# Zero rows up to 128 for two small products, and one matmul of 80 columns for both one-hot halves

### What is the reference?

```python
# layer 0: aggregation with a mean over incoming edges
msg = feat[src] * eweight
agg = jax.ops.segment_sum(msg, dst, num_segments=n)
deg = jax.ops.segment_sum(jnp.ones(...), dst, num_segments=n)
h_neigh = agg / jnp.maximum(deg, 1.0)[:, None]
x = x + (concat([h_neigh, feat]) @ W.T + b)
# layer 0: experts
h = relu(einsum('td,edh->teh', x_flat, W1) + b1)      # 8 experts, 512 hidden
y = einsum('teh,ehd->ted', h, W2) + b2
out = einsum('ted,te->td', y, combine)                # combine: gate weights
# layer 1: relu projection, squares summed over edges, root; experts with gelu, 256 hidden
```

### Which lines change?

`spread`, `b2s` and `cT` become 128 partitions high, filled with zeros once at the start; the spread and bias products then run over all 128 rows. In the first layer's sums the high half of the gathered rows is multiplied with both halves of the one-hot matrix in one matmul of 80 columns, so a group takes 16 such products (8 of 80 columns, 8 of 40) and 4 counting products in place of 24 and 4, all of 40 columns. The result of a group has five blocks of 40 columns in `psE` where it had three, `psE` holds two groups of the first layer where it held four, and VectorE adds the second halves of the two feature blocks in an operation of its own.

```diff
-        spread = sb("spread", [3 * NX, NX, P], BF16)
+        spread = sb("spread", [P, NX, P], BF16)
...
-        b2s = [sb(f"b2s{i}", [CP * NX, D], BF16) for i in range(2)]
+        b2s = [sb(f"b2s{i}", [P, D], BF16) for i in range(2)]
...
-        cT = [sb(f"cT{i}", [CP * NX, T], BF16) for i in range(2)]
+        cT = [sb(f"cT{i}", [P, T], BF16) for i in range(2)]
...
+                self.cols, self.EB = (5, 1)[i], (2, 8)[i]
...
-                assert len(gs) <= 4
+                assert len(gs) <= l.EB
...
-                    o = q * l.parts * W
+                    o = (g % l.EB) * l.cols * W
                     if l.i == 0:
                         for h in range(KD):
+                            u = o + 2 * h * W
                             for k in range(SUB):
-                                for m, (x, y) in enumerate(PARTS):
-                                    c = x * D + h * P
-                                    mm(psE[:, o + h * W:o + (h + 1) * W], l.ring[:, r, k, c:c + P],
-                                       ohw0[:, q, k, y, :], start=(k == 0 and m == 0),
-                                       stop=(k == SUB - 1 and m == 2))
+                                hi, lo = (l.ring[:, r, k, x * D + h * P:x * D + (h + 1) * P] for x in range(2))
+                                mm(psE[:, u:u + 2 * W], hi, ohw0[:, q, k, :, :].rearrange("p c n -> p (c n)"),
+                                   start=(k == 0), stop=False)
+                                mm(psE[:, u:u + W], lo, ohw0[:, q, k, 0, :], start=False, stop=(k == SUB - 1))
                         for k in range(SUB):
-                            last = mm(psE[:, o + 2 * W:o + 3 * W], ones_h[:, :], oh0[:, q, k, :],
+                            last = mm(psE[:, o + 4 * W:o + 5 * W], ones_h[:, :], oh0[:, q, k, :],
                                       start=(k == 0), stop=(k == SUB - 1))
...
-                mm(psC[:, 0:l.TT[t]], spread[:, e, :], cT[t % 2][0:3 * NX, 0:l.TT[t]], start=True, stop=True)\
+                mm(psC[:, 0:l.TT[t]], spread[:, e, :], cT[t % 2][:, 0:l.TT[t]], start=True, stop=True)\
                     .then_inc(l.spread_ready, 1)
...
             dve.memset(ones_h[:, :], 1.0)
+            for zeros in (spread[:, :, :], b2s[0][:, :], b2s[1][:, :], cT[0][:, :], cT[1][:, :]):
+                link(dve.memset(zeros, 0.0))
...
+                    o = (g % l.EB) * l.cols * W
+                    ps = psE[:, o:o + l.cols * W].rearrange("p (k n) -> p k n", k=l.cols)
                     v = acc[:, 0:l.parts, bass.ds(regs[g], W)]
-                    o = (g % l.OB) * l.parts * W
-                    ps = psE[:, o:o + l.parts * W].rearrange("p (k n) -> p k n", k=l.parts)
+                    if l.i == 0:
+                        v2 = acc[:, 0:KD, bass.ds(regs[g], W)]
+                        link(tt_(v2, v2, ps[:, 1:4:2, :], ALU.add))
+                        ps = ps[:, 0:5:2, :]
                     tt_(v, v, ps, ALU.add).then_inc(l.window_added, 1)
```

More of the change, by code:

```diff
@@ L968, in _ @@
             dve.tensor_copy(ident_h[:, :], ident[:, :])
-            link(dve.tensor_copy(spread[:, :, :].rearrange("k e p -> k (e p)"), spread_f))
+            link(dve.tensor_copy(spread[0:3 * NX, :, :].rearrange("k e p -> k (e p)"), spread_f))
             dve.sem_inc(s_ready, 1)
@@ L1014, in scales @@
                 dve.wait_ge(l.b2_loaded, 16 * CP)
-                bb, n = b2s[l.i][:, :], CP * NX
+                bb, n = b2s[l.i][0:CP * NX, :], CP * NX
                 link(ts_(b2f, b2f, l.s_w2[0:n, :], None, ALU.mult))
@@ L1461, in weights_copied @@
                 act.wait_ge(l.combT_summed, u + 1)
-                f(cT[u % 2][:, 0:l.TT[u]].rearrange("k (s p) -> k s p", p=P), cps[0:CP * NX, 0:l.BT[u], :], ACT.Copy)\
+                f(cT[u % 2][0:CP * NX, 0:l.TT[u]].rearrange("k (s p) -> k s p", p=P), cps[0:CP * NX, 0:l.BT[u], :], ACT.Copy)\
                     .then_inc(l.comb_ready, 1)
```

### What does the profiler show before the change?

How to read it: one execution, slowest core, us unless ns; L and a number is a source line. 1 busy time by engine, 2 the same in 40 slices (tenths; PEclk the granted TensorE clock), 3 DMA queues, 4 the chain that set the end, 5 groups by cost and what they waited for, 6 DMA issues and landing times.

```text
span 2796.9 us, 47418 instructions
## 1 busy us (share of the span) xinstructions
PE 2348.9 (84%) x17989; PEld 1385.7 (50%) x17989; DVE 1766.5 (63%) x4319; ACT 1134.1 (41%) x1835; POOL 1676.3 (60%) x1678
## 2 busy tenths in 40 slices
PE   0137999999999999999999835588888888889997
PEld 0134555555555555555457724445444444444556
DVE  8475777767667777676666634355555655555665
ACT  4023444444444444444546601133333333333466
POOL 3677657566575565654430067777777777777730
PEclk9998999999999999999999955599999999999999
DMA  5633333233332333332220122122222222222210
GB/s 204 248 115 102 104 97 110 90 112 95 93 111 88 101 105 91 116 90 78 72 64 19 59 75 62 52 64 70 69 63 59 71 70 71 67 58 69 65 46 10
DMA packets 115790, 238.02 MB, mean 85 GB/s; under 512 B 30290, under 2 KB 69452, under 8 KB 115044
## 3 DMA queue, kind: packets, MB, share of 16 engines
q0 software_dynamic: 66560, 163.68, 21.1%
q1 hardware_dynamic: 48996, 71.26, 7.4%
HBM read 209.16 MB, written 25.67 MB: 84 GB/s over the span
## 4 chain that ended last, share of the span: by engine, by line
PE 51%; POOL 29%; issue 11%; DVE 5%; DMA 2%; ACT 1%; POOLq 0%; DVEq 0%; SPq 0%; ACTq 0%
POOL ring L592 29%; PE psY L716 19%; PE psH L685 18%; PE psE L667 4%; PE psM L780 3%; PE psC L692 1%; DMA ring<-table,src_s 1%; PE psM L732 1%; PE psM L740 1%; PE psE L671 1%; DVE t0st L907 1%; DVE hid L1280 1%; DVE hsc L1286 1%; PE psE L675 0%; PE psM L727 0%
## 5 line engine op out<-in xcount | busy, mean ns | idle before, releaser
L592 POOL DMA_INDIRECT ring<-table,src_s x1664 | 1646.7, 990 | 955.7 <-issue 637.6
L685 PE MATMUL psH<-xnT,wbuf 128*128 128x512 f16 (+2 forms) x4032 | 903.6, 361 | 1.5 <-ACT hid L1469 1.5
L716 PE MATMUL psY<-hsc,wbuf 128*128 128x512 f16 (+2 forms) x4032 | 892.4, 357 | 10.7 <-DVE acc L1119 6.8
L1469 ACT ACTIVATE hid<-psH,b,scl 128x512 f32<-128x512 f32 (+2 forms) x672 | 486.4, 724 | 958.0 <-PE psH L685 956.8
L1280 DVE TENSOR_TENSOR hid<-hid,psC 128x512 f32<-128x512 f32 (+2 forms) x672 | 416.4, 620 | 558.4 <-ACT hid L1469 332.4
L716 PEld LDWEIGHTS psY<-hsc,wbuf 128*128 128x128 f16 x4032 | 388.8, 99 | 416.9 <-issue 28.9
L685 PEld LDWEIGHTS psH<-xnT,wbuf 128*128 128x128 f16 x4032 | 373.1, 102 | 313.2 <-issue 33.0
L675 PE MATMUL psE<-ohbuf,ring 128*128 128x40 f32 x1664 | 259.4, 311 | 196.6 <-DMA ring<-table,src_s 196.0
L1286 DVE TENSOR_TENSOR hsc<-hid,hsc 128x512 f16<-128x512 f32 (+2 forms) x672 | 417.3, 621 | 0.3 <-ACT hsc L1477 0.3
L1477 ACT ACTIVATE hsc<-hid 128x512 f16<-128x512 f32 (+2 forms) x672 | 380.6, 566 | 12.4 <-DVE hid L1280 11.7
L675 PEld LDWEIGHTS psE<-ohbuf,ring 128*128 128x128 f32 x1664 | 237.5, 219 | 249.7 <-DMA ring<-table,src_s 238.8
(11 more groups left out here) (155 smaller groups left out, 1693.6 us busy)
## 6 DMA issues: line engine op xcount, KB each, us to landing
ring<-table,src_s POOLq DMA_INDIRECT x1664
wbuf<-w_in SPq DMA_DIRECT2D x2, 4096.0 KB, 20.9
wbuf<-x_in SPq DMA_DIRECT2D x7, 896.0 KB, 13.1
table<-ring SPq DMA_DIRECT2D x7, 896.0 KB, 3.6
feat<-table SPq DMA_DIRECT2D x11, 512.0 KB, 4.1
xin<-x_in SPq DMA_DIRECT2D x11, 512.0 KB, 3.8
x_d<-x SPq DMA_DIRECT2D x11, 512.0 KB, 3.1
xin<-x_d SPq DMA_DIRECT2D x11, 512.0 KB
```

The costliest lines, as they stand in the source:

```text
L592: pool.indirect_dma_start(out=l.ring[:, g % l.R, k, :], out_offset=None, in_=l.table, in_offset=bass.IndirectOffsetOnAxis(ap=src_s[:, c:c ...
L685: last = mm(psH[n % 2][:, 0:l.TT[t]], l.w1(e, i, k, c), x[:, j, k, 0:l.TT[t]], start=(k == 0 and m == 0), stop=(k == KD - 1 and m == 2))
L716: last = mm(psY[d][:, 0:l.TT[t]], l.w2(e, i, c, d), h[:, j, 0:l.TT[t]], start=False, stop=(n == l.M - 1 and m == 2))
L1469: f(hid[n % 4][:, 0:l.TT[t]], psH[n % 2][:, 0:l.TT[t]], (ACT.Relu, ACT.Gelu)[l.i], scale=l.un_up, bias=l.b1[:, n // l.HC, n % l.HC:n % l.H ...
```

### What were the times without the change?

| | before |
|---|---|
| time, median of 3 runs (lowest to highest) | 2797.59 us (2789.29 to 2799.94) |
| the profiled execution: own time, span | 2798.88 us, 2796.9 us |
| TensorE matmuls, busy | 2348.9 us, 84% of the span, 17989 instructions |
| VectorE, ScalarE, GpSimd, busy | 63%, 41%, 60% |
| mean granted TensorE clock | 0.940 |
| chain that ended last, by engine | TensorE 51%, GpSimd 29%, issue 11%, VectorE 5%, DMA 2%, ScalarE 1% |
| the same by line, largest | L592 gather 29%, L716 `down` 19%, L685 `up` 18%, L667 sums 4% |
| 2100 to 2400 us (second layer): TensorE, VectorE, GpSimd busy | 253.66, 173.49, 228.68 us |

### Faster or slower?

| | before | after |
|---|---|---|
| time, median (lowest to highest, 4 runs each) | 2796.64 us (2789.29 to 2799.94) | 2762.02 us (2761.64 to 2766.6) |
| the profiled execution: span | 2796.9 us | 2764.7 us |
| mean granted TensorE clock | 0.940 | 0.936 |
| period of a full first-layer tile (from one store of its result to the next) | 112.46 us | 109.51 us |
| last store of the first layer starts at | 1605.52 us | 1568.74 us |

The account below looks back on a forecast made before the run. The prediction took TensorE, filled by the first layer's expert network, as the bound. Spread products 22 us, bias products 2 and sums 25 make 49, less 4 for VectorE's addition: 2797.6 - 45 = 2752 us, range 2735 to 2778.

Parts of the forecast that it names:

- What bounds the kernel: First layer, about 350 to 1400 us: its expert network fills TensorE, so every TensorE slot removed there shortens the kernel.
- a spread product of few rows: First layer's 112 spread products of 24 rows: full height saves 0.20 us each, 22 us together.
- Bias products: The few bias products: running them at full height saves 2 us more.
- The 80-column sums: First layer's sums: 0.57 us for each group in place of 0.71, 25 us for some 180 groups.
- VectorE's second addition: First layer's sums: about 0.3 us more VectorE work for each group, mostly hidden; 4 us taken off for TensorE's waits.
- The rival that VectorE would pace all steps with sums: First layer's sums: added VectorE work costs 63 us against 49 saved, about 2812 us; chance of any slower result 0.04.
- Second layer: Second layer: it waits mostly for GpSimd's gathers, so the change earns little there, except in the last 200 us.

### Why was the prediction right?

The forecast was 45 us less, with a range of 19.6 to 62.6; 34.6 were measured.

- **What bounds the kernel, right.** The forecast held that the first layer's expert network fills TensorE, so that slots taken from it shorten the kernel. TensorE was busy 349.81 of 350 us there, at a granted clock of 1.00, and a full tile became 2.95 us shorter (112.46 to 109.51). The first layer's last store came 36.8 us earlier, the whole kernel 34.6 us.
- **Main cause: a spread product of few rows broke TensorE's stream.** The spread product ran over 24 rows; with zero rows up to 128 alone, sums unchanged, the kernel took 2773.93 us, 22.6 less, and the spread product and the six before it 1.51 us in place of 1.70. The 22 us put down for it were right. What breaks is the loading ahead: before, the weights of the spread product and of the one behind it were loaded only as their own matmul began (within 0.01 us), after, 0.21 to 0.22 us earlier, under the product before. The reason was not quite right: the forecast reckoned with full height and took 2 us off for bias products of 72 rows too, as if anything short of it costs. With the spread product over 64 rows the time stayed at 2797.12 us and the product cost the same as with 24; with 72 it cost the same as with 128. The Trainium skill (TensorE: Matmul & The Clock Gate, LDWEIGHTS) says that a weight load of 32 rows takes as long as one of 128. The trace nearly agrees for the load itself (91 ns for 24 rows and 99 for 128); the cost lies in when the load starts. The Trainium skill (TensorEngine Tiling (Array Packing), Tiling Modes) lists setups of the array with tiles of 32 and of 64 rows. The step between 64 and 72 fits that, though no trace here shows how the array is set up, so the reason for the step stays open.
- **Bias products: 2 us forecast, nothing found.** They had 72 rows and ran at 0.22 us each before and after. The gap ahead of them (an `up` step of 1.52 us, the same after) is the wait for ScalarE to empty the accumulators, to which the list of waits puts down 4.4 us in eight waits from 500 to 1400 us in either kernel.
- **The 80-column sums: right in kind, too large.** The step was eight products at 34 ns and twelve at 25, 0.57 us for a group, 0.14 less than before, 25 us in all for 180 groups. A group took 0.60 us: a pair of 80 and 40 columns runs at 61 ns rather than 59, and the four counting products took 0.10. That is 0.11 us less than before, an estimate of some 20 us for 180 groups (the trace has 182 from the first spread product to the last of this layer). That 40 columns run at the pace of the weight load was argued from 25 ns against 17; no run here tells the load from another cost for each product.
- **VectorE's second addition: 4 us forecast, 6.3 measured.** Leaving it out took the time of the changed kernel from 2762.02 to 2755.74 us. Most of it hides, as argued from VectorE's free 29%, but a free share is a mean: in the part of each tile in which VectorE also computes the gate weights, TensorE waited for it, about 0.7 us in each tile. The rival that VectorE would pace all steps with sums did not come about; with the sums alone the kernel took 2782.78 us, 13.7 less.
- **Second layer, nearly right.** Little was expected there but for its last part. From the first layer's last store to the end pass 1191.4 us before and 1196.0 after; in five more kernels, with parts of the change or other heights, it was 1188.3 to 1194.0. With 24 or 64 rows it was 1188.3 to 1191.4, with 72 or 128 1190.3 to 1196.0: these overlap and show no gain, and whether a few us were lost stays open. Its spread products lost their gaps too (0.22 us, the median, from the start of the last product of `down` to that of the spread product, where it was 0.31), but GpSimd's gathers, 29% of the chain that ended last, set its pace; that was argued and not tried by a run.

By the runs: 22.6 from the zero rows, 20 from the sums (13.7 measured with the addition, 6.3 for it), less 6.3 for the addition, 36.3 in all against 34.6 for the whole change. The terms that were mis-sized are the sums (25 forecast, 20 found), the bias products (2 and 0) and the addition (4 and 6.3); all three erred to the same side, so the time in the range is not owed to errors that cancel.

### What carries over to other kernels?

Where TensorE is full, look for products of 64 rows or fewer between full ones: zero rows up to 72, in the same instruction, took 0.19 us off each spread product here (512 columns, 24 rows of data), while going from 24 to 64 rows or from 72 to 128 gave nothing. Heights between 64 and 72 and other widths were not run. A wider moving operand (more columns in one product) pays while the products are so narrow that time does not go with their columns (25 ns at 40 columns, 35 at 80), but what it leaves for VectorE to add has to be weighed in the part of the period where VectorE is fullest, not by its mean.

### What did the runs show of the hardware?

- A product of 24 or 64 rows among products of 128, 512 columns wide, took 0.41 us of TensorE's time at a granted clock of 1.00 (0.10 ahead of it and 0.31 to the next); one of 72 or 128 rows took 0.22.
- The difference is the loading ahead: weight loads of 91 ns (24 rows) and 99 ns (128 rows) last nearly as long, but from 290 to 1540 us every load of a spread product of 24 or 64 rows, and of the product behind it, began within 0.01 us of its matmul; with 72 or 128 rows it began 0.21 to 0.22 us ahead, in the median.
- Changes of type do not break the stream: the spread product is bf16 between f16 products and takes 0.22 us to the next start at 72 and 128 rows, with 1.29 to 1.30 us for the six f16 products ahead of it, as elsewhere.
- Three kernels with the same second layer (128 rows in the spread product) differ there by 5.7 us (1190.3 to 1196.0 in single profiled executions), while the full first-layer tiles of a kernel mostly repeat to 0.02 us. Small differences are better read from the first layer's stores than from the end.
